# Convolution with features on partitions, x read also with channels first, relu on ScalarE, in a fused audio tower on one Trainium2 core

## The chip, the cores and the metric

The kernel runs on one core of one Trainium2 chip. A core has five engines that run beside each other and wait for one another by semaphores: PE (TensorE, matrix products), DVE (VectorE), ACT (ScalarE), POOL (GpSimd) and SP (SyncE), which here issues the loads and stores. The metric is the device time of one execution of the whole program in microseconds (us), as the median of the runs shown; less is better.

## The reference

What is computed, cut to what matters here. x has 16 sequences of 750 rows with 64 channels; after a convolution of 9 taps there are L = 742 tokens of F = 128 features. All numbers are float32.

```python
# tokens: convolution, scaled by the norm of its window, tanh, bias, relu
conv = conv1d(x, kernel)                                   # [16, 742, 128]
wsq = window_sum(sum(x*x, axis=-1), 9)
scale = where(sqrt(wsq) < 1, 1, 1 / (sqrt(wsq) + 1e-7))
h = relu(tanh(conv * scale * LAM) + bias)
# attention: gated delta rule over the tokens, here solved in blocks of 106 tokens
xn = layernorm(h)
q, k, v = [causal_conv4(xn @ W.T + b) for W, b in (q, k, v)]
q, k, v = l2norm(silu(q)), l2norm(silu(k)), silu(v)
alpha, beta = sigmoid(xn @ Wa.T), sigmoid(xn @ Wb.T)
S_t = alpha*(S - beta*(S k) k^T) + beta * v k^T;  o_t = S_t q      # scan over t
h = h + (rmsnorm(o) * silu(xn @ Wg.T)) @ Wo.T
# experts: each of 8 takes its best 1024 tokens
x2 = layernorm(h);  choose by softmax(x2 @ Wr)
h.scatter_add(weight * (gelu(x2[idx] @ W1) @ W2))
```

## The kernel before

The program has two phases, tokens_phase and experts_phase. Only the first is touched. It cuts the work into 28 parts ("halves"): four sequences (Q = 4) by one chunk of T = 106 tokens, so that a tile is 106 partitions by 4 x 128 features, or 128 features by 4 x 106 tokens (W = 424). Even and odd halves have their own set of buffers (q = 0 or 1) and their own four PSUM banks.

Each half goes through five stages, and each engine has one written list of the steps that it does in a slot. In slot s, half s loads x and does the convolution; half s-1 does its layernorm, the projections, the gates and the causal taps; half s-2 builds and inverts its triangular system (its first part: 16 x 16 blocks on DVE, by way of a DRAM zone through which the blocks are rearranged); half s-3 merges the blocks, solves, and updates the state; half s-4 norms the result, turns it and makes the routing logits. With at(step, s - k) in the lists, 32 slots run, the first four and the last four only partly filled. An engine does its list strictly in order, so a step that waits holds up all that stands behind it. Nothing but these lists sets the order.

Names used below, with the lines of the kernel before:

- load (310) reads x twice, the second time one row later, into the two halves of the channels of xin; turn_x (434) turns it to channels on partitions in four transposes, take_x (683) copies that to xT; convolve (451) makes 4 x 5 products with xT as the stationary operand and conv_w moving, 128 columns each, the result in tokens.
- squares (1316, POOL) and sum_squares (897, DVE), window (441, PE), window_sum (902, DVE), window_root (1322, POOL), window_inverse and window_scale (908, 913, DVE) make wcol, the scale of tanh (698, ACT). bias_tokens (1335, POOL) adds the bias, cut_tokens (1342, POOL) is the relu into hN. residue (1349, POOL) adds the output bias to hN.
- count_x (927) and moments_x (932) take the statistics of hN on DVE, spread_x and root_x (1357, 1353) the root on POOL, shift_x (937) the shift, norm_x (705, ACT) the layernorm.
- tap (977, DVE) is one of three multiply-adds for each of q, k and v: two inputs in SBUF, 128 x 424; first_tap (1408) is the fourth, on POOL. silu (678, ACT; a helper's line) stands behind them, and turn_k (511, PE) waits for silu of k.
- square_k (782, ACT), cut_k (1388, POOL), inverse_k, coefficients, system (993, 999, 1010, DVE) make the triangular system ua from products_kk. write_system (326, SP) sends it to the zone, read_blocks (335) fetches the blocks ub, cut_blocks (1056) to eights_right_sum (1164) invert them on DVE, write_inverse, read_inverse (343 to 353) bring them back as diag, and expand (1432, POOL) spreads them.
- invert_p, invert_xy (411, 569, PE), take_p (678, ACT) and merge_inv, merge_invT (1033, DVE) merge two levels of blocks; invert_p_last, take_p_last, invert_y_last and merge_last (1183) the last; solve (411) and updates (1190, the tile u) use the inverse.
- right_side (1026), outputs (1198), state (1205), gate_o (1223), residual (1232, the tile h2N), count_h2, moments_h2, shift_h2 (927, 932, 937) are further DVE steps; root_h2 (1353, POOL) lies between the last two, norm_h2 (833, ACT) behind them.

## Time and profile before

| | |
|---|---|
| median of 3 runs | 1330.32 us (1325.48 to 1333.56) |
| the profiled execution | 1332.53 us, of which the span of its instructions 1330.7 us |
| tokens phase | to about 1006.7 us of the span, when the first load of the experts phase is issued |
| busy over the span | PE 1039.3 us (78%), DVE 844.6 (63%), ACT 755.4 (57%), POOL 714.3 (54%) |
| granted PE clock | mean 0.882 of full speed |

The page of the profile gives each engine's busy time over the whole span, the span in 40 slices, the chain that ended last and the costliest groups of instructions; a line of a group names the line of the kernel, the engine, the operation, out<-in, the shape, how often, then the busy time in us and the mean ns of one, and the idle time before it with what ended it. The span has two halves with different limits, so its shares say little of the part that is changed: for this case the views that count are the timelines of single engines over one slot in the middle of the tokens phase, where the same slot comes back every 31.8 us.

### The profile page before, as it was taken

The page shows a single profiled execution, that of the slowest core. Times are in us where ns is not written, and L with a number is a line of the kernel's source. Part 1 is how long each engine was busy: PE and PEld are TensorE (multiplying, and loading weights), DVE is VectorE, ACT ScalarE, POOL GpSimd, SP SyncE. Part 2 cuts the span into 40 slices and gives each one's busy share as a digit, 9 for nine tenths or more (in the row PEclk, how much of TensorE's full clock was granted, in tenths as well). Part 3 has the DMA queues.
Part 4 walks back from the last instruction along what each step waited for, and adds up shares of the span by engine and source line. Part 5 has one row for each costly group of instructions (what it writes and reads, how often), then busy time and mean ns, then how long its engine had stood idle before and what let it go on. Part 6 is the DMA issues. An engine that isn't in the chain of part 4 may idle for free. (4 is left out here: it accounts for less than half of the span.)

```text
span 1330.7 us, 22819 instructions
## 1 busy us (share of the span) xinstructions
PE 1039.3 (78%) x7382; PEld 836.4 (63%) x7382; DVE 844.6 (63%) x2822; ACT 755.4 (57%) x1971; POOL 714.3 (54%) x816
## 2 busy tenths in 40 slices
PE   2689998998999999999999899898761113888983
PEld 2467777777777777777777777777641112565552
DVE  2357778778778888888787777877324874233120
ACT  2556777777777777777777777776341001433431
POOL 0455665656655666566565566664110005678875
PEclk9769999999999999999999999997655555888887
DMA  3000111111111111111111111110002001334332
GB/s 89 0 13 15 28 27 31 31 28 28 28 28 28 31 30 29 28 29 28 27 31 30 28 28 27 27 28 21 19 17 71 0 1 48 56 60 76 59 55 26
DMA packets 115064, 42.87 MB, mean 32 GB/s; under 512 B 70516, under 2 KB 112404, under 8 KB 114948
## 3 DMA queue, kind: packets, MB, share of 16 engines
q1 hardware_dynamic: 102772, 32.85, 10.3%
q0 software_dynamic: 11264, 8.40, 4.7%
q8 instruction: 59, 0.97, 0.3%
q14 instruction: 57, 0.47, 0.1%
q10 hardware_dynamic: 912, 0.19, 0.1%
HBM read 23.00 MB, written 18.40 MB: 31 GB/s over the span
## 5 line engine op out<-in xcount | busy, mean ns | idle before, releaser
L977 DVE SCALAR_TENSOR_TENSOR act<-lin,vec,act 128x424 f32<-128x424 f32 x252 | 199.5, 792 | 5.0
L451 PE MATMUL bank<-conv_w,xT 128*106 128x128 f32 (+1 forms) x1120 | 163.5, 289 | 0.0
L451 PEld LDWEIGHTS bank<-conv_w,xT 128*106 128x106 f32 (+1 forms) x1120 | 133.0, 172 | 27.1 <-issue 0.5
L1928 POOL DMA_INDIRECT xs<-x_rows,idx x64 | 62.6, 979 | 136.2 <-DVE idx L1877 117.0
L411 PE MATMUL bank<-inv,ua 106*106 106x64 f32 (+1 forms) x672 | 76.0, 259 | 58.8 <-DVE inv L1033 35.1
L1938 POOL DMA_INDIRECT out<-y,idx x64 | 100.7, 1573 | 32.3 <-issue 18.3
L411 PEld LDWEIGHTS bank<-inv,ua 106*106 106x106 f32 (+1 forms) x672 | 63.8, 162 | 74.2 <-DVE inv L1033 44.5
L1408 POOL TENSOR_SCALAR act<-lin,vec 128x424 f32<-128x424 f32 x84 | 72.9, 873 | 17.1 <-PE bank L411 9.7
L1681 PE MATMUL bank<-xsT,w1s 128*128 128x512 f32 x128 | 77.3, 746 | 3.8 <-ACT hid L1736 3.8
L1898 DVE TENSOR_TENSOR y<-bank,b2s 128x512 f32<-128x512 f32 x16 | 11.1, 692 | 106.7 <-PE bank L1690 94.1
L1456 POOL TENSOR_TENSOR ue<-u,dec 106x512 f32<-106x512 f32 x28 | 32.3, 1153 | 83.5 <-DVE u L1190 83.5
L411 PE MATMUL bank<-invT,ps 106*106 106x64 f32 (+1 forms) x672 | 73.2, 256 | 1.5 <-ACT ps L678 0.5
L411 PEld LDWEIGHTS bank<-invT,ps 106*106 106x106 f32 (+1 forms) x672 | 65.1, 168 | 7.2 <-ACT ps L678 6.8
L678 ACT ACTIVATE lin<-bank,vec 128x424 f32<-128x424 f32 x84 | 50.8, 604 | 32.2 <-PE bank L465 32.2
L1316 POOL TENSOR_TENSOR xsq<-xin 114x256 f32<-114x256 f32 x28 | 17.6, 629 | 95.3 <-DMA xin<-in_x 92.9
L678 ACT ACTIVATE ps<-bank 106x256 f32<-106x256 f32 (+1 forms) x84 | 32.0, 381 | 64.4 <-PE bank L411 63.8
L1719 ACT ACTIVATE found<-bank 128x432 f32<-128x432 f32 x16 | 7.6, 528 | 106.3 <-PE bank L1651 106.3
L833 ACT ACTIVATE x2N<-h2N,hshift,hroot 106x128 f32<-106x128 f32 x112 | 46.1, 482 | 38.2 <-DVE hshift L937 38.1
L411 PE MATMUL bank<-st,act 128*106 128x128 f32 x448 | 64.1, 289 | 1.7 <-DVE pt L1018 1.7
L411 PEld LDWEIGHTS bank<-st,act 128*106 128x106 f32 x448 | 56.8, 181 | 13.4 <-issue 9.2
L1388 POOL TENSOR_SCALAR kcut<-ksq 106x4 f32<-106x4 f32 x28 | 6.7, 240 | 101.2 <-ACT bank L782 101.2
L1690 PEld LDWEIGHTS bank<-w2s,hid 128*128 128x128 f32 x512 | 58.4, 192 | 3.8 <-issue 3.8
(236 smaller groups left out, 3054.3 us busy)
## 6 DMA issues: line engine op xcount, KB each, us to landing
x_rows<-x2N SPq DMA_DIRECT2D x28, 212.0 KB
out<-h2N SPq DMA_DIRECT2D x28, 212.0 KB
xin<-in_x SPq DMA_DIRECT2D x28, 114.0 KB
xin<-in_x SPq DMA_DIRECT2D x28, 113.0 KB
ub<-zone SPq DMA_DIRECT2D x28, 112.0 KB
zone<-ua SPq DMA_DIRECT2D x168, 4.0 KB
w1s<-in_w SPq DMA_DIRECT2D x8, 256.0 KB, 2.9
w2s<-in_w SPq DMA_DIRECT2D x8, 256.0 KB, 3.5
```

The source lines that it names most:

```text
L411: m = nc.tensor.matmul(dst(i), lhs(i), rhs_(i), start=True, stop=True)
L451: m = nc.tensor.matmul(pD(q, 0, i), xT[q][p0:128, i, tap:tap + T], conv_w[p0:128, k, :], start=(k == 0), stop=(k == 4))
L678: nc.scalar.activation(dst, src, fn, **kw).then_inc(S[done][q], 1)
L833: by_sequence("x2_done", q, lambda i: nc.scalar.activation(x2N[q][:, i, :], h2N[q][:, i, :], ACT.Identity, bias=hshift[q][:, i:i + 1], sca ...
L977: inc(nc.vector.scalar_tensor_tensor(tiles(act[j][q]), lin[j][q][:, :, k:k + T], v(V_CW + DW * j + k), tiles(act[j][q]), ALU.mult, ALU.add ...
L1316: inc(nc.gpsimd.tensor_tensor(xsq[q][:, :, :], xin[q][:, :, 0:CIN], xin[q][:, :, 0:CIN], ALU.mult), "xsq_done", q)
L1408: inc(nc.gpsimd.tensor_scalar(tiles(act[j][q]), lin[j][q][:, :, 0:T], v(V_CW + DW * j), v(V_CB + j), ALU.mult, ALU.add), "tap0_done", q)
L1456: inc(nc.gpsimd.tensor_tensor(tiles(ue[q], 128), tiles(u[q], 128), along(tiles(dec[q])[:, :, T - 1], 128), ALU.mult), "ue_done", q)
L1681: nc.tensor.matmul(banks[2 + f % 2][:, :], w1s[j][:, f * 128:(f + 1) * 128], xsT[j][:, h * 512:(h + 1) * 512], start=True, stop=True)\
L1690: m = nc.tensor.matmul(banks[4 + h][:, g * 128:(g + 1) * 128], hid[h * FC + f][:, g * 128:(g + 1) * 128], w2s[j][:, f, :], start=(f == 0), ...
L1928: nc.gpsimd.indirect_dma_start(xs[e % RING][:, g, :], None, x2_rows, bass.IndirectOffsetOnAxis(idx[:, e, g:g + 1], 0)).then_inc(gathered[e ...
L1938: nc.gpsimd.indirect_dma_start(rows, bass.IndirectOffsetOnAxis(idx[:, e, HALF_T * h + g:HALF_T * h + g + 1], 0), y[e % 2][h][:, g, :], Non ...
```

## The change

- x is also passed with its channels first (in_xt). A new step load_turned reads it straight into xT, in two DMAs of 64 partitions (the second one token later), and turn_x and take_x go away. load reads x once, for the squares alone.
- convolve uses conv_w as the stationary operand and xT moving: 5 products of 424 columns in place of 20 of 128 (each product is two passes in the trace, as before). The result has features on partitions; take_conv (ACT) copies it to cv, and turn_conv (PE) turns it to tokens in four transposes, from where tanh reads it.
- cut_tokens, the relu, goes from POOL to ACT.
- bias_gates waits for link_done (the copy of k's projection) in place of link_ready.
- The ACT table loads are left out in the first and the last slots, where nothing needs them; four in each full slot stay.
- The lists of all five engines are written in another order. Among it: count_x and moments_x stand at the end of the slot before; norm, counts and store of h2 one slot earlier; write_system and products_kq at the end of the slot before; right_side behind the first tap; residue one half later (s - 2) and before window_root; root_h2 behind bias_tokens.

Its core (the rest is the new order of the lists, and the argument x_turned passed down):

```diff
+        x_c = x_turned.rearrange("b c t -> c b t")
                 def load(h):
                     q, n, o, ch = part(h)
                     wait_prev("xsq_done", h)
-                    wait_prev("xT_ready", h)
+                    sp.dma_start(xin[q][:, :, :], x_t[bass.ds(ch * T, XS), bass.ds(o * 2 * Q + q * Q, Q), :])\
+                        .then_inc(S["xin_loaded"][q], 16)
+
+                def load_turned(h):
+                    q, n, o, ch = part(h)
+                    wait_prev("conv_ready", h)
                     for s in range(2):
-                        sp.dma_start(xin[q][0:XS - s, :, s * CIN:(s + 1) * CIN],
-                                     x_t[bass.ds(ch * T + s, XS - s), bass.ds(o * 2 * Q + q * Q, Q), :])\
-                            .then_inc(S["xin_loaded"][q], 16)
+                        sp.dma_start(xT[q][64 * s:64 * s + 64, :, :],
+                                     x_c[:, bass.ds(o * 2 * Q + q * Q, Q), bass.ds(ch * T + s, XR)])\
+                            .then_inc(S["xT_loaded"][q], 16)
...
                 def convolve(h):
                     q, n, _, _ = part(h)
-                    wait("xT_done", h)
+                    pe.wait_ge(S["xT_loaded"][q], 32 * n + 32)
+                    wait_prev("rhs_done", h)
+                    for k in range(5):
+                        p0 = 64 if k == 4 else 0
+                        tap = 2 * k if k < 4 else TAPS - 2
+                        m = nc.tensor.matmul(bank(q, 0)[:, 0:W], conv_w[p0:128, k, :], xT[q][p0:128, :, tap:tap + T],
+                                             start=(k == 0), stop=(k == 4))
+                    m.then_inc(S["conv_ready"][q], 1)
+
+                def turn_conv(h):
+                    q, n, _, _ = part(h)
+                    wait("cv_done", h)
                     for i in range(Q):
-                        for k in range(5):
-                            p0 = 64 if k == 4 else 0
-                            tap = 2 * k if k < 4 else TAPS - 2
-                            m = nc.tensor.matmul(pD(q, 0, i), xT[q][p0:128, i, tap:tap + T], conv_w[p0:128, k, :],
-                                                 start=(k == 0), stop=(k == 4))
-                    m.then_inc(S["conv_ready"][q], 1)
+                        m = nc.tensor.transpose(pD(q, 0, i), t(cv, q, i), c(IDENT, 128, 128))
+                    m.then_inc(S["convT_ready"][q], 1)
...
+                def take_conv(h):
+                    q, n, _, _ = part(h)
+                    wait("conv_ready", h)
+                    act_("cv_done", q, cv[q][:, :], bank(q, 0)[:, 0:W], ACT.Copy)
...
+                def cut_tokens(h):
+                    q, n, _, _ = part(h)
+                    wait("bias_done", h)
+                    wait_prev("xn_done", h)
+                    wait_prev("res_done", h)
+                    act_("relu_done", q, hN[q][:, :, :], th[q][:, :, :], ACT.Relu)
...
                 def bias_gates(h):
                     q, n, _, _ = part(h)
-                    wait("link_ready", h)
+                    wait("link_done", h)
...
-                    at(residue, s - 1)
+                    at(residue, s - 2)
```

What the new lists do is seen best in the instructions as they stand. DVE before, from outputs (oN) to residual (h2N): the nine taps (act<-lin,vec,act) stand in four groups with other steps between them.

```order
L1198 SCALAR_TENSOR_TENSOR oN<-bank,eg,oread 106x128 x4
L977 SCALAR_TENSOR_TENSOR act<-lin,vec,act 128x424 x3
L902 TENSOR_SCALAR wcol<-bank 106x4
L1216 SCALAR_TENSOR_TENSOR osq<-osq,qeps 106x4
L977 SCALAR_TENSOR_TENSOR act<-lin,vec,act 128x424
L1223 TENSOR_TENSOR xg<-bank,gate 128x424
L977 SCALAR_TENSOR_TENSOR act<-lin,vec,act 128x424 x2
L1205 SCALAR_TENSOR_TENSOR st<-st,eg,bank 128x128 x4
L908 RECIPROCAL wcol<-wcol 106x4
L913 TENSOR_SCALAR wcol<-wcol 106x4
L977 SCALAR_TENSOR_TENSOR act<-lin,vec,act 128x424 x3
L1232 SCALAR_TENSOR_TENSOR h2N<-bank,oroot,hb 106x128 x4
```

DVE now, from gates (gab) to moments_h2 (hmom), the same place in the slot (line numbers are those of the changed file).

```order
L1009 SCALAR_TENSOR_TENSOR gab<-zab,eab 106x8
L1245 TENSOR_TENSOR xg<-bank,gate 128x424
L999 SCALAR_TENSOR_TENSOR act<-lin,vec,act 128x424
L1238 SCALAR_TENSOR_TENSOR osq<-osq,qeps 106x4
L1048 SCALAR_TENSOR_TENSOR rhs<-bank,eg,vN 106x128 x4
L919 TENSOR_REDUCE ssq<-xsq 114x4
L999 SCALAR_TENSOR_TENSOR act<-lin,vec,act 128x424 x6
L924 TENSOR_SCALAR wcol<-bank 106x4
L1254 SCALAR_TENSOR_TENSOR h2N<-bank,oroot,hb 106x128 x4
L949 BN_STATS hstat<-h2N 106x6 x4
L954 BN_AGGR hmom<-hstat 106x2 x4
```

Six taps now follow one another directly between sum_squares (ssq) and window_sum (wcol); right_side (rhs) has come in before them, count_h2 and moments_h2 behind residual.

POOL before, from decayed_updates (ue) to decays (dec): residue (hb) is not in this stretch, it comes later, ahead of bias_tokens.

```order
L1456 TENSOR_TENSOR ue<-u,dec 106x512
L1316 TENSOR_TENSOR xsq<-xin 114x256
L1401 TENSOR_SCALAR qeps<-qsq 106x4
L1408 TENSOR_SCALAR act<-lin,vec 128x424
L1416 TENSOR_TENSOR gl<-cst,gab 106x424
L1408 TENSOR_SCALAR act<-lin,vec 128x424 x2
L1322 TENSOR_TENSOR wcol<-wcol,cst 106x4
L1329 TENSOR_SCALAR wcol<-wcol 106x4
L1353 TENSOR_TENSOR oroot<-osq,cst 106x4
L1432 TENSOR_TENSOR invT<-diag,cst 106x4x112
L1422 TENSOR_TENSOR dec<-dec,cst 106x424
```

POOL now, from the three first taps (act) to root_h2 (hroot).

```order
L1423 TENSOR_SCALAR act<-lin,vec 128x424 x3
L1431 TENSOR_TENSOR gl<-cst,gab 106x424
L1338 TENSOR_TENSOR xsq<-xin 114x256
L1368 TENSOR_TENSOR oroot<-osq,cst 106x4
L1364 TENSOR_TENSOR hb<-hN,row_b 106x512
L1457 COPY lin<-lin 128x4x3 x3
L1447 TENSOR_TENSOR invT<-diag,cst 106x4x112
L1344 TENSOR_TENSOR wcol<-wcol,cst 106x4
L1351 TENSOR_SCALAR wcol<-wcol 106x4
L1437 TENSOR_TENSOR dec<-dec,cst 106x424
L1403 TENSOR_SCALAR kcut<-ksq 106x4
L1357 TENSOR_TENSOR th<-th,row_b 106x512
```

Residue (hb), the halo copies (lin) and expand (invT) now stand between root_o (oroot) and window_root (wcol), which waits for window_sum on DVE; the relu (hN) is gone from POOL, and spread_h2 and root_h2 follow directly behind bias_tokens (th).

## Rows read from the trace of the kernel before

**Rows 1.** Tile hN over the run; busy time by stage (columns: engines, PEclk, DMA).

```profile
L1342 POOL TENSOR_SCALAR hN<-th x28: 1927/1937/1946, 36.7 to 897.1; 106x512 f32<-106x512 f32 x28
300.00:400.00 100.00, 91.13 (x717) 75.41 (x718) 80.08 (x266) 72.94 (x203) 60.57 (x74) 1.00 0.12 29
```

**Rows 2.** Timeline of DVE, one slot (start us, us, what, [idle before <-releaser]).

```profile
204.33 0.68 DVE L1190 TENSOR_TENSOR u<-bank,coef 106x512 f32<-106x512 f32 x1
...
222.28 1.13 DVE L1232 SCALAR_TENSOR_TENSOR h2N<-bank,oroot,hb 106x128 f32<-106x128 f32 x4 [0.28 <-PE bank L411]
224.54 0.18 DVE L993 RECIPROCAL kinv<-kcut 106x4 f32<-106x4 f32 x1 [1.13 <-POOL kcut L1388]
...
225.29 1.03 DVE L1010 SCALAR_TENSOR_TENSOR ua<-bank,coef,dec 106x106 f32<-106x106 f32 x4 [0.38 <-PE bank L411]
...
230.15 0.87 DVE L927 BATCH_NORM_STATS2 xstat<-hN 106x6 f32<-106x128 f32 x4 [1.46 <-POOL hN L1342]
...
231.66 0.43 DVE L1033 COPY_PREDICATED inv<-cst,bank 106x256 f32<-106x256 int32 x1
...
235.09 1.12 DVE L1026 SCALAR_TENSOR_TENSOR rhs<-bank,eg,vN 106x128 f32<-106x128 f32 x4
236.13 0.68 DVE L1190 TENSOR_TENSOR u<-bank,coef 106x512 f32<-106x512 f32 x1
```

**Rows 3.** Timeline of PE in the same slot.

```profile
208.39 0.88 PE L482 MATMUL bank<-xn,lin_w 128*128 128x424 f32 x2
...
214.21 5.77 PE L451 MATMUL bank<-conv_w,xT 128*106 128x128 f32 x40
...
229.53 0.91 PE L411 MATMUL bank<-invT,ps 106*106 106x64 f32 x8
```

**Rows 4.** Timelines of DVE and POOL in that slot, and the tap's group.

```profile
205.09 1.16 POOL L1456 TENSOR_TENSOR ue<-u,dec 106x512 f32<-106x512 f32 x1 [2.35 <-DVE u L1190]
205.40 0.87 DVE L1063 TENSOR_TENSOR prod<-nb 112x8 f32<-112x8 f32 x1
206.52 0.17 DVE L1078 TENSOR_TENSOR prod<-nb 112x8 f32<-112x8 f32 x1
218.42 0.98 POOL L1432 TENSOR_TENSOR invT<-diag,cst 106x448 f32<-106x448 f32 x1
219.36 1.49 POOL L1422 TENSOR_TENSOR dec<-dec,cst 106x424 f32<-106x424 f32 x1
220.02 1.29 DVE L977 SCALAR_TENSOR_TENSOR act<-lin,vec,act 128x424 f32<-128x424 f32 x1
221.35 0.66 DVE L977 SCALAR_TENSOR_TENSOR act<-lin,vec,act 128x424 f32<-128x424 f32 x1
L977 DVE SCALAR_TENSOR_TENSOR act<-lin,vec,act 128x424 f32<-128x424 f32 x252 | 199.5, 792 | 5.0
```

**Rows 5.** Timelines of ACT and POOL: tanh, the bias, a root.

```profile
224.38 1.13 ACT L698 ACTIVATE th<-bank,wcol 106x128 f32<-106x128 f32 x4
226.82 1.27 POOL L1335 TENSOR_TENSOR th<-th,row_b 106x512 f32<-106x512 f32 x1
230.52 1.03 POOL L1353 TENSOR_TENSOR hroot<-hmom,cst 106x4 f32<-106x4 f32 x1
```

**Rows 6.** Two gaps of PE with the same products behind them; PEclk behind the first.

```profile
94.93 1.68 PE L411 MATMUL bank<-inv,ua 106*106 106x64 f32 x8 [1.74 <-ACT inv L678]
158.65 0.96 PE L411 MATMUL bank<-inv,ua 106*106 106x64 f32 x8 [0.87 <-ACT inv L678]
95.00:99.00 4.00, 4.00 (x26) 4.00 (x26) 0.59 (x4) 3.35 (x21) 2.83 (x4) 0.58 0.00 0
```

**Rows 7.** One us in which the second read of x runs (last columns: DMA share, GB/s).

```profile
523.00:524.00 1.00, 1.00 (x11) 1.00 (x12) 0.97 (x2) 0.50 (x1) 0.93 (x1) 1.00 0.08 18
```

**Rows 8.** Timelines of POOL and of SP's queue: first squares, last store of h2.

```profile
24.86 0.61 POOL L1316 TENSOR_TENSOR xsq<-xin 114x256 f32<-114x256 f32 x1 [16.21 <-DMA xin<-in_x]
998.15 0.27 SPq L372 DMA_DIRECT2D out<-h2N  x1
```

More of the change, by code:

```diff
@@ L96, in constants, with tower @@
     return c
-def tower(nc, x, consts, vecs, rows, wconv, wlin, wab, bab, wr, w1, b1, w2, b2, slots, out, x2_rows, logits, zone, ranks):
+def tower(nc, x, x_turned, consts, vecs, rows, wconv, wlin, wab, bab, wr, w1, b1, w2, b2, slots, out, x2_rows, logits, zone, ranks):
     f32, bf16, i32, u32 = mybir.dt.float32, mybir.dt.bfloat16, mybir.dt.int32, mybir.dt.uint32
@@ L107, in tower @@
         wr_sb = ctx.enter_context(nc.sbuf_tensor("wr_sb", [128, E], f32))
-        tokens_phase(nc, banks, cst, wr_sb, x, consts, vecs, rows, wconv, wlin, wab, bab, wr, out, x2_rows,
+        tokens_phase(nc, banks, cst, wr_sb, x, x_turned, consts, vecs, rows, wconv, wlin, wab, bab, wr, out, x2_rows,
                      logits, zone, f32, i32, ACT, X)
@@ L111, in tower, with tokens_phase @@
                       f32, bf16, i32, u32, ACT, X)
-def tokens_phase(nc, banks, cst, wr_sb, x, consts, vecs, rows, wconv, wlin, wab, bab, wr, out, x2_rows,
+def tokens_phase(nc, banks, cst, wr_sb, x, x_turned, consts, vecs, rows, wconv, wlin, wab, bab, wr, out, x2_rows,
                  logits, zone, f32, i32, ACT, X):
@@ L136, in tokens_phase @@
         ab_b = sb("ab_b", [128, 2])
-        xin = pair("xin", [XS, Q, 2 * CIN])
+        xin = pair("xin", [XS, Q, CIN])
         xsq = pair("xsq", [XS, Q, CIN])
@@ L142, in tokens_phase @@
         wcol = pair("wcol", [T, Q])
+        cv = pair("cv", [128, W])
         th = pair("th", [T, Q, F])
@@ L671, in _ @@
                     at(lambda h: invert_p(h, 5), s - 2)
+                    at(products_kq, s - 1)
             @block.scalar
@@ L678, in act_ @@
                     nc.scalar.activation(dst, src, fn, **kw).then_inc(S[done][q], 1)
-                def take_x(h):
-                    q, n, _, _ = part(h)
-                    wait("xT_ready", h)
-                    act_("xT_done", q, xT[q][:, :, :],
-                         bank(q, 0)[:, 0:Q * XR].rearrange("p (i t) -> p i t", i=Q), ACT.Copy)
                 def by_sequence(done, q, work):
@@ L848, in _, with table @@
                 sc.wait_ge(weights_loaded, 16 * NW)
+                loaded = [SILU_SET]
                 nc.scalar.preload_act_table_set(SILU_SET)
+                def table(name, s, behind):
+                    if loaded[-1] != name and any(0 <= s - k < HALVES for k in behind):
+                        loaded.append(name)
+                        nc.scalar.preload_act_table_set(name)
                 sc.wait_ge(cleared, 11)
                 for s in range(SLOTS):
-                    at(lambda h: take_p(h, 5), s - 3)
+                    at(take_x2, s - 4)
+                    at(take_p_last, s - 3)
@@ L860, in _ @@
                     at(take_q, s - 1)
-                    at(take_x2, s - 4)
-                    at(take_read, s - 3)
+                    at(take_key, s - 1)
                     at(exp_gates, s - 1)
+                    at(take_v, s - 1)
                     at(log_gates, s - 1)
-                    at(take_key, s - 1)
-                    at(take_x, s)
+                    table(SILU_SET, s, [1])
+                    at(square_o, s - 3)
+                    at(take_gate, s - 1)
+                    table(LOG_SET, s, [1])
@@ L877, in _ @@
-                    at(exp_running, s - 1)
-                    nc.scalar.preload_act_table_set(SILU_SET)
+                    at(take_conv, s)
                     at(take_k, s - 1)
@@ L1250, in _ @@
                 for s in range(SLOTS):
-                    at(count_h2, s - 4)
-                    at(moments_h2, s - 4)
-                    at(count_x, s - 1)
-                    at(weights_of, s - 2)
-                    at(shift_h2, s - 4)
-                    at(lambda h: merge_inv(h, 5), s - 3)
-                    at(lambda h: merge_invT(h, 5), s - 3)
-                    at(moments_x, s - 1)
-                    at(merge_last, s - 3)
-                    at(shift_x, s - 1)
-                    at(right_side, s - 2)
+                    at(lambda h: merge_inv(h, 5), s - 3)
+                    at(lambda h: tap(h, 2, 3), s - 2)
+                    at(shift_x, s - 1)
+                    at(lambda h: merge_invT(h, 5), s - 3)
+                    at(merge_last, s - 3)
+                    at(weights_of, s - 2)
                     at(updates, s - 3)
@@ L1302, in _ @@
                     at(lambda h: merge_inv(h, 4), s - 2)
+                    at(shift_h2, s - 3)
                     at(lambda h: merge_invT(h, 4), s - 2)
+                    at(count_x, s)
+                    at(moments_x, s)
             @block.gpsimd
```

127 lines of the change are left out of this document (57 added, 70 removed).

## The prediction

> **What bounds the kernel now.** I read tile hN first, since it is written once per half: 28 times, from 36.7 to 897.1 us, so one slot lasts (897.1 - 36.7) / 27 = 31.87 us, and most of the tokens phase is 27 such periods [rows 1]. No engine fills it. Between 300 and 400 us PE is busy 91%, DVE 80%, ACT 73%, POOL 61%, at the full clock [rows 1]. So the question is which chain comes round once per slot. The timeline of DVE over one slot shows it, from one u (204.33) to the next (236.13), 31.80 us, in three parts [rows 2]:
>
> - S, from u to the end of h2N (222.28 + 1.13 = 223.41): 19.08 us, of which DVE waits 0.28. Nearly all is work in the order of its list.
> - From there to the end of ua (225.29 + 1.03 = 226.32): 2.91 us, with waits of 1.13 (for POOL's kcut) and 0.38, so 1.40 of work.
> - M, from there to the next u: 9.81 us, a chain through PE, ACT and DVE. PE ends its first merge product at 229.53 + 0.91 = 230.44 [rows 3], 4.12 after ua. DVE takes it only at 231.66 [rows 2], 5.34 after ua, because count_x (xstat) stands ahead in its list and waits 1.46 for POOL's relu. Then 4.47 to u.
>
> So S is limited by DVE's instructions, M by latency and one badly placed wait; PE has about 9% to spare.
>
> **What the change does to PE.** convolve takes 5.77 us in 40 passes of 128 columns [rows 3]. The nearest row for the new form is a projection of 424 columns, two passes, 0.88 [rows 3]: five make 5 x 0.88 = 4.4. By columns of the old form it would be 5.77 x 4240 / 5120 = 4.8. I take 4.4. turn_conv has as many transposes as turn_x had, so PE's work falls by 1.0 to 1.4 us of 0.911 x 31.87 = 29.0 per period. That sets a floor of some 28 us and is not itself a gain, as PE alone does not set the period.
>
> **What it does to S.** Count_x and moments_x leave M; the chain to the end of ua becomes one run of DVE work:
>
> - what is there now: 19.08 - 0.28 + 1.40 = 20.20;
> - right_side comes in before u's part ends: + 1.12 [rows 2];
> - count_h2 and moments_h2 come in behind residual: + 0.87 by the row of xstat, the same form [rows 2]; moments has no row here, I take 0.4 as an estimate between 0.17 (a small DVE instruction [rows 4]) and 0.87;
> - one tap moves out to the other side: - 0.66 [rows 4].
>
> That is 21.93. The waits of 1.13 and 0.38 go, since kcut and kk now have other DVE work ahead of them.
>
> Then the taps. POOL's list now has residue, the halo copies and expand beside the six taps. A tap alone takes 0.66; beside POOL's dec (219.36, 1.49 us) one took 1.29, and it ended with the hold, 0.46 after dec did [rows 4]. L1063, a small operation with two inputs in SBUF, took 0.87 beside ue and ended when ue did, where the same shape, L1078, takes 0.17 [rows 4]. So a POOL instruction holds such a DVE operation until it is over. Residue is a 106 x 512 addition like the bias, 1.27 [rows 5], expand 0.98 [rows 4]: up to 2.25 us of holds. The holds of today go: the nine taps average 0.792, 9 x (0.79 - 0.66) = 1.2 [rows 4]. Net + 1.05 at most, - 1.2 at least if none of the new ones falls on a tap. I take + 0.7, as a hold that begins within a tap costs only what is left of it. S becomes 22.65.
>
> The Trainium skill, "SBUF — State Buffer", section "SBUF: two separate sides", speaks against this order: GpSimd and a VectorE operation with two SBUF inputs share one pair of ports as an exclusive lock for a whole instruction, so a tap waits it out in full. The rows of L1063 agree (0.87 for 0.17); by the rule taken strictly the net hold would be 1.05 and the period some 0.35 longer than below, about 9 us in all.
>
> **What it does to M.** The wait of 1.46 for the relu leaves it. In its place merge products of PE stand behind shift_h2, which waits for root_h2, and that stands on POOL behind bias_tokens, which waits for tanh: 1.13 + 1.27 + 1.03 [rows 5] and two small steps and a merge, 4.65 in all from the end of window_scale. That stands about 1.4 before the end of ua, as many as system and its neighbours take, so PE's first merge ends some 0.75 later than now: 4.12 + 0.75 = 4.87 after ua. DVE then takes it at once. Behind it 4.47 is left today, and right_side, which stands there just ahead of u, is gone; I take 4.0 (3.5 to 4.47). M becomes 8.85.
>
> **Period.** 22.65 + 8.85 = 31.5, against 31.87: 0.37 saved, x 27 = 10 us. Bounds: 29.5 to 32.0, from the holds (- 1.2 to + 1.05) and the last stretch (3.5 to 4.47).
>
> **Start and end.** The first squares wait 16.21 us for x [rows 8], and the first relu comes at 36.7 [rows 1]. x's second read runs with a DMA share of 0.08 at 18 GB/s, that is on 0.08 x 16 = 1.3 engines [rows 7]; 113 rows x 4 x 64 x 4 bytes are 116 KB, 6.4 us at that speed. One such read and the turn through PE and ACT go: - 5, between - 0.8 (the relu alone, 1.94 on POOL [rows 1] against about 1.13 on ACT [rows 5]) and - 6.5. At the end the last h2 is stored at 998.15 [rows 8], 8.5 us before the phase ends; with norm, counts and store one slot earlier I take - 3, between 0 and - 5.
>
> **Edits with no cost of their own.** The dropped ACT table loads stand in slots where ACT is mostly idle. bias_gates waits for k's copy in place of k's projection, some 0.6 later; behind it on ACT stands little that DVE needs soon, and if that cover is gone it is up to 0.6 per period. The load stands behind store_logits on SP now, but many us ahead of the convolution. write_system goes to the end of the slot before; the zone's round trip is then needed in the next slot's cut, with about a microsecond to spare. take_conv is the copy that take_x was. ACT gains the relu, about 1.1 of 31.9 at 73% [rows 1].
>
> **The sum.** The profiled execution took 1332.53, 0.17% above the median: 1332.5 - 10 - 5 - 3 = 1314.5, so 1314 us.
>
> **Rivals.**
>
> A, faster: residue, the copies and expand miss the taps (POOL is then early, while right_side and ssq run). S is 21.93 - 1.2 = 20.75, the period 29.6, still above PE's 28. 2.3 x 27 = 62, with 8 from the ends 1262. For it: POOL is idle 39% and could be early. Against it: the six taps stand in one row just where POOL's list has these steps. 23%.
>
> B, slower: the clock. Conv, turn_x and projections now fill PE between DVE's taps; in the new order PE does the short convolution (4.4) and then waits in turn_k for silu of k behind the five to six taps: 6 x 0.66 + 2.25 of holds + the silu, against conv and the window, which leaves PE idle for 1.1 to 2.3 us. Behind a gap of 1.74 eight products took 1.68, behind one of 0.87 they took 0.96, and the clock granted behind the longer was 0.58 over 4 us, so mostly 1.2 GHz instead of 2.4 [rows 6]. If each slot has such a drop, 4 x (1 - 0.58) = 1.7 us of PE's work is lost in it; what lands in M's chain, one or two blocks of + 0.7, decides. It is slower than before from 0.67 us per period on (0.37 saved and 8 / 27 = 0.3 from the ends). At + 1.0 over my 31.5 the time is 1314 + 27 = 1341, and more, to about 1400, if the clock stays low for half a slot. For it: the gap lies on the wrong side of 0.87. Against it: the phase of today runs at 1.00 between 300 and 400 with its own gaps of 9% in all [rows 1]. 25%.
>
> C, slower too: the turned reads go at 18 GB/s like today's second read [rows 7]: two of 6.3 us each, 12.6 behind one another, against about 9 that SP's order gives them, 3.6 to 4 more per period, about 1430. For it: no row shows a read of this shape. 4%.
> The Trainium skill, "DMA: Bandwidth & Descriptors", section "Why a DMA increments its semaphore by 16 and not by 1", has the number of DMA engines as the largest up to 16 that divides the slowest dimension: 1 for 113 rows, 16 for 64 partitions. The share of 0.08 agrees for 113 rows; by the rule C would not occur.
>
> D: the change doesn't do what it says, the convolution is no shorter (5.77 again). It runs beside the taps, off the loop, so the time would be my forecast's. It has no chance of its own.
>
> **How the numbers follow.** My forecast 45% (1300 to 1328), A 23% (1245 to 1295), B 25% (1335 to 1400), C 4%, something else 3%. From 1250 to 1370 lie all of the first, some four fifths of A and of B, so 8 in 10. A measurement tells about 0.5%, 6.7 us: faster is below 1323.7, slower above 1337. Of my own case about three quarters lie below that line, with A 0.57; most of B, C and the rest are slower, 0.26; the rest, 0.17, is within.
>
> **What would show it.** Tile hN's mean period: 31.5, against 29.6 for A and 32.5 for B. In DVE's timeline, the taps beside residue and expand: two or three of over 1 us, or all at 0.66 (A). From the end of ua to u: 8.85, with PE's wait for shift_h2 in it. PE's idle time before turn_k, and the clock and the length of blocks of eight behind it: 0.96 or 1.68. The arrival of xT before the convolution, or PE waiting for it (C). The first hN at about 32 in place of 36.7. I am wrong if the period falls below 30.5, or if PE waits elsewhere than named.

## The result: 3.2% less time, where 1.2% was forecast

The changed kernel takes 1287.2 us (median of 4 runs, 1280.4 to 1290.9), the kernel before 1329.9 on the same chip: a ratio of 0.9675, 95% interval 0.9625 to 0.9725. The forecast was 1314. The sign, the range (1250 to 1370) and most of the mechanism held; the gain is more than twice the one that was summed up, so the sum has terms of the wrong size, and one is missing.

The profiled execution of the changed kernel has a span of 1285.0 us, against 1330.7. First the tile hN over the run and one slot in the middle by engines, the changed kernel and then the kernel before (columns as in [rows 1]).

```profile
L685 ACT ACTIVATE hN<-th x28: 629/630/632, 30.7 to 858.3; 106x512 f32<-106x512 f32 x28
...
185.15:216.02 30.87, 27.44 (x202) 21.27 (x201) 25.43 (x84) 24.00 (x68) 17.59 (x23) 1.00 0.14 33
```

```profile
204.33:236.13 31.80, 28.94 (x230) 24.05 (x230) 25.39 (x84) 23.52 (x67) 19.71 (x24) 1.00 0.13 29
```

A slot fell from 31.80 to 30.87 us. DVE works as long as before, 25.43 for 25.39; what went is its idle time, from 6.4 to 5.4. PE lost 1.5 us of work. DVE's timeline in that slot and the run of six taps in the next, to be read against [rows 2, 4]:

```profile
185.15 0.69 DVE L1212 TENSOR_TENSOR u<-bank,coef 106x512 f32<-106x512 f32 x1 [0.71 <-PE bank L419]
...
202.23 1.12 DVE L1254 SCALAR_TENSOR_TENSOR h2N<-bank,oroot,hb 106x128 f32<-106x128 f32 x4
...
206.21 1.03 DVE L1032 SCALAR_TENSOR_TENSOR ua<-bank,coef,dec 106x106 f32<-106x106 f32 x4 [0.34 <-PE bank L419]
207.67 0.43 DVE L1055 COPY_PREDICATED inv<-cst,bank 106x256 f32<-106x256 int32 x1 [0.42 <-PE bank L419]
209.56 0.16 DVE L959 SCALAR_TENSOR_TENSOR hshift<-hmom,hroot 106x4 f32<-106x4 f32 x1 [1.46 <-POOL hroot L1368]
...
211.92 0.44 DVE L1055 COPY_PREDICATED inv<-cst,bank 106x256 f32<-106x256 int32 x1 [0.67 <-PE bank L419]
...
216.02 0.69 DVE L1212 TENSOR_TENSOR u<-bank,coef 106x512 f32<-106x512 f32 x1 [0.71 <-PE bank L419]
...
228.06 5.32 DVE L999 SCALAR_TENSOR_TENSOR act<-lin,vec,act 128x424 f32<-128x424 f32 x6
```

From u to the end of ua (206.21 + 1.03) it is 22.09 us, from there to the next u 8.78: the forecast had 22.65 and 8.85. The waits for kcut and for the relu are gone; in the second part DVE now waits 1.46 us for root_h2 ahead of shift_h2. PE and POOL beside the six taps:

```profile
228.40 4.00 PE L451 MATMUL bank<-xT,conv_w 128*128 128x424 f32 x10
233.46 0.65 PE L518 MATMUL bank<-cst,act 128*106 128x128 f32 x4 [1.06 <-ACT act L685]
```

```profile
227.83 1.27 POOL L1364 TENSOR_TENSOR hb<-hN,row_b 106x512 f32<-106x512 f32 x1
229.04 1.26 POOL L1457 COPY lin<-lin 128x12 f32<-128x12 f32 x3
230.27 1.39 POOL L1447 TENSOR_TENSOR invT<-diag,cst 106x448 f32<-106x448 f32 x1
```

The convolution takes 4.00 for 5.77 [rows 3], PE then idles 1.06 us for silu of k, and the turn behind it runs at full speed (the clock was 1.00 in the slot). Residue, the halo copies and expand do stand beside the taps.

By place, in the spans: the first relu comes 6.0 us earlier (30.7 for 36.7); the 27 periods to the last relu are 32.8 shorter, of which 27 x 0.93 = 25.1 by the steady slot and 7.7 in the first slots, which take 26.1, 28.3 and 30.5 us, against 31.7, 31.6 and 31.9; and from the last relu to the end it is 6.9 less. Together 45.7. Over all 27 periods the mean is 30.65.

### The profile page after: what moved, and what is told of

The parts are those of the page before. It is cut to its first block and busy times, and to the rows that moved or that the text cites. A ratio compares the mean times of both kernels' runs of the same rounds, so it can differ in the third digit from the quotient of the medians.

```text
span 1285.0 us, 21152 instructions
## 1 busy us (share of the span) xinstructions
PE 984.6 (77%) x6542; PEld 748.3 (58%) x6542; DVE 846.5 (66%) x2822; ACT 749.1 (58%) x1983; POOL 656.7 (51%) x788
## 5 line engine op out<-in xcount | busy, mean ns | idle before, releaser
L999 DVE SCALAR_TENSOR_TENSOR act<-lin,vec,act 128x424 f32<-128x424 f32 x252 | 208.2, 845 | 3.0
L1423 POOL TENSOR_SCALAR act<-lin,vec 128x424 f32<-128x424 f32 x84 | 64.7, 779 | 117.7 <-PE bank L419 99.8
L451 PE MATMUL bank<-xT,conv_w 128*128 128x424 f32 x280 | 114.1, 544 | 0.0
L685 ACT ACTIVATE act<-act 128x424 f32<-128x424 f32 x84 | 46.8, 557 | 72.0 <-DVE act L999 71.3
L419 PEld LDWEIGHTS bank<-inv,ua 106*106 106x106 f32 (+1 forms) x672 | 62.9, 160 | 32.8 <-DVE inv L1055 28.9
L1695 PE MATMUL bank<-xsT,w1s 128*128 128x512 f32 x128 | 74.6, 722 | 5.3 <-ACT hid L1750 5.3
L451 PEld LDWEIGHTS bank<-xT,conv_w 128*128 128x128 f32 x280 | 49.3, 192 | 46.5 <-issue 46.5
L419 PE MATMUL bank<-act 128*106 128x106 f32 x448 | 55.8, 269 | 6.4 <-ACT bank L795 5.2
L576 PE MATMUL bank<-ps,invT 106*106 106x64 f32 x448 | 53.4, 265 | 8.9 <-DVE invT L1055 8.0
L419 PE MATMUL bank<-st,act 128*106 128x128 f32 x448 | 60.2, 279 | 0.0
```

Of the source, the lines that this page charges most:

```text
L419: m = nc.tensor.matmul(dst(i), lhs(i), rhs_(i), start=True, stop=True)
L451: m = nc.tensor.matmul(bank(q, 0)[:, 0:W], conv_w[p0:128, k, :], xT[q][p0:128, :, tap:tap + T], start=(k == 0), stop=(k == 4))
L576: nc.tensor.matmul(half(q, 3, i), d(invT, q, i)[:, 0:T], blocks(d(ps, q, i), lev, 0), start=True, stop=True)
L685: nc.scalar.activation(dst, src, fn, **kw).then_inc(S[done][q], 1)
L999: inc(nc.vector.scalar_tensor_tensor(tiles(act[j][q]), lin[j][q][:, :, k:k + T], v(V_CW + DW * j + k), tiles(act[j][q]), ALU.mult, ALU.add ...
L1423: inc(nc.gpsimd.tensor_scalar(tiles(act[j][q]), lin[j][q][:, :, 0:T], v(V_CW + DW * j), v(V_CB + j), ALU.mult, ALU.add), "tap0_done", q)
```

## Experiments

Each experiment runs beside the kernel before on its chip, whose median was 1331 to 1334 there; so ratios are compared. The changed kernel has 0.9675.

**e_conv: the new convolution in the old order.**

```diff
-                    at(turn_x, s)
...
                     at(turn_k, s - 1)
+                    at(turn_conv, s)
...
-                    at(take_x, s)
...
+                    at(take_conv, s)
                     at(exp_running, s - 1)
```

The steps themselves are those of the changed kernel.

> The order of before with the new convolution alone (x turned read from in_xt, five products of 424 columns, the copy and four transposes); relu, table loads and all lists otherwise as before. Theory W: in the kernel before, PE has no gap between the turn of xn (204.90) and the end of project_out (222.25), so the convolution (5.77 us) and turn_x (0.55) lie on the path after all: kN on ACT waits for exp_running behind them, and DVE waits 0.28 and 1.13 for what follows. With some 2 us less on PE these two waits go: period 31.80 to 30.4 or 30.7, with the start 6 to 10 us shorter, about 1290 (1285 to 1300). Rival P, the prediction's step: the convolution runs beside the taps, off the loop, period still 31.8, only the start gains: about 1320 to 1324.

Measured: 1302.1 us, 0.975 (0.9695 to 0.9804), steady period 31.08. Between the two, nearer to W. On DVE h2N no longer waits, and the wait for kcut fell from 1.13 to 0.77:

```profile
315.53 1.13 DVE L1238 SCALAR_TENSOR_TENSOR h2N<-bank,oroot,hb 106x128 f32<-106x128 f32 x4
317.43 0.18 DVE L999 RECIPROCAL kinv<-kcut 106x4 f32<-106x4 f32 x1 [0.77 <-POOL kcut L1394]
```

So in the old order the convolution does lie on the path: it stood in a stretch of PE without a gap, and kN on ACT waited behind it. Two single slots move the whole time as well, against each other: the third takes 42.5 us (before: 31.9), which is taken up with e_fill, and the one from the 26th u to the 27th takes 29.2 (before: 38.9), which is taken up with the end.

**e_relu: the relu on ACT in the old order.**

```diff
                     at(square_q, s - 1)
+                    at(cut_tokens, s)
...
                     at(bias_tokens, s)
-                    at(cut_tokens, s)
```

> The kernel before with the relu on ACT (behind square_q) instead of POOL, nothing else. Theory W: DVE's wait of 1.46 for the relu goes, the merge product that was done at 230.44 is taken at once instead of 231.66: period 31.80 to about 30.6, some 1297 (1293 to 1305). Rival: something else ends last in that stretch (the turn of the blocks, the roots on POOL), and the wait only changes its name: 1325 to 1330.

Measured: 1317.7 us, 0.9876 (0.9801 to 0.9951), steady period 31.18: half of what W expected. The wait for the relu was worth 0.62 of its 1.46 us. Here too the third slot is long, 37.9 us.

**e_both: both edits, old order.** The diffs of e_conv and e_relu together.

> Both of the two edits, in the order of before. If the two waits lie behind one another in the loop (theory W), the gains add: period about 29.3, some 1258 to 1268, and the new order of the lists in the changed kernel would cost time. If the order is what brings the gain (rival), this is 1310 to 1320, well above the changed kernel's 1287.

Measured: 1299.8 us, 0.9737 (0.9693 to 0.9781): hardly less than e_conv alone. As whole times the gains did not add, and the theory's 29.3 had priced both waits too high. In the slots they do add where PE keeps its clock: 31.80 - 0.72 - 0.62 = 30.46, and the shorter slots here take about 30.5. In the others DVE's h2N waits again, longer than before, for PE at half its clock. PE, DVE and a stretch of PE's clock (columns as in [rows 1]) in one slot:

```profile
309.31 1.10 PE L459 MATMUL bank<-cst,cv 128*106 128x128 f32 x4 [1.19 <-ACT cv L685]
310.20 0.91 PE L557 MATMUL bank<-cst,invT 106*106 106x106 f32 x4
310.90 1.86 PE L419 MATMUL bank<-lin_w,xg 128*106 128x128 f32 x8
```

```profile
312.81 1.12 DVE L1246 SCALAR_TENSOR_TENSOR h2N<-bank,oroot,hb 106x128 f32<-106x128 f32 x4 [1.52 <-PE bank L419]
```

```profile
310.00:312.00 2.00, 2.00 (x12) 2.00 (x11) 1.25 (x2) 1.99 (x6) 0.13 (x1) 0.50 0.14 42
```

Behind a gap of 1.19 us on PE the granted clock is 0.50, that is 1.2 instead of 2.4 GHz, and project_out takes 1.86. Not in every slot: at 278.85, behind a gap of the same 1.19, the same turn took 0.65, and e_conv has this gap of 1.19 with steady periods of 31.07 to 31.12. Here most periods alternate between about 30.5 and 30.9.

**e_fill: the same, with needless work on PE.** turn_k's transposes are done three times.

```diff
                     wait("edec_done", h)
-                    for i in range(Q):
+                    for i in list(range(Q)) * 3:
                         m = nc.tensor.transpose(pD(q, 0, i), t(act[1], q, i), c(IDENT, 128, 128))
```

> As e_both (old order, new convolution, relu on ACT), but turn_k's four transposes are done three times over, the same values into the same place: 1.0 us more of PE's work per slot, put where PE idles 1.19 us before turn_conv. In e_both the products behind that gap took 1.10 for 0.65 and 1.86 for 1.04 in a slot with the granted clock at 0.50, and DVE's h2N waited 1.52 for them. Clock theory (rival B of the prediction, in the old order): with the gap closed the drop goes, period 30.70 to about 29.9, 1300 to about 1278 (1270 to 1288), though PE does more. Rival: the gap and the clock have nothing to do with one another, and the added work is in the way or hidden: 1298 to 1315.

Measured: 1278.1 us, 0.9594 (0.9526 to 0.9661). More work on PE makes e_both faster by 1.5%, as the clock theory said. PE in a slot:

```profile
326.64 1.52 PE L518 MATMUL bank<-cst,act 128*106 128x128 f32 x12
328.48 0.65 PE L459 MATMUL bank<-cst,cv 128*106 128x128 f32 x4 [0.32 <-ACT cv L685]
```

The gap is 0.32, and all steady periods are 30.46, the sum of the two gains (the expectation had 29.9; the mean of e_both is 30.7). The larger part comes from the third slot: 42.7 us in e_both, 31.8 here. PE's clock there, e_both and then e_fill:

```profile
90.00:100.00 10.00, 9.47 (x53) 9.03 (x53) 3.18 (x13) 2.11 (x3) 1.09 (x2) 0.50 0.22 49
100.00:110.00 10.00, 9.51 (x45) 7.80 (x42) 5.28 (x17) 3.69 (x10) 2.58 (x7) 0.50 0.01 2
```

```profile
90.00:100.00 10.00, 8.86 (x80) 8.01 (x81) 5.86 (x21) 6.32 (x14) 3.53 (x7) 0.96 0.22 50
100.00:110.00 10.00, 9.82 (x50) 6.81 (x49) 8.32 (x28) 4.87 (x17) 4.23 (x7) 0.87 0.03 4
```

PE is 95% busy in e_both there, and stays at half its clock. This kernel keeps the old order, with both edits and the useless transposes, and its interval overlaps the changed kernel's (0.9625 to 0.9725). So what the new order of the lists gains over e_both, closing that one gap gains as well. In its steady slot the new order is even behind (30.87 for 30.46); it is ahead in the first slots, where its third relu comes at 85.0 us and that of e_fill at 90.9.

**e_resid: residue and the halo copies away from the taps** (changed kernel).

```diff
                     at(root_x, s - 1)
+                    at(behind_merge, s - 3)
+                    at(residue, s - 2)
+                    at(move_halo, s - 2)
                     at(decayed_updates, s - 3)
...
-                    at(residue, s - 2)
-                    at(move_halo, s - 2)
                     at(expand, s - 2)
```

Behind_merge is a wait of POOL for merge_invT of the level before.

> The changed kernel with residue and the halo copies moved on POOL from beside the six taps to behind the last merge of the level before (a wait on invT_done), where POOL is idle for 4.1 us. If POOL's operations hold taps on the path (theory H), their 1.27 and 0.5 to 1.2 come out of the run of six taps: period 30.87 to about 29.2, 1287 to about 1245. Rival: the taps' end is hidden up to the end of the convolution on PE, which waits only 1.06 for silu of k, so at most 1.06 is gained: 1258 to 1262. Second rival: holds are not on the path at all: 1284 to 1290.

Measured: 1267.3 us, 0.9487 (0.9439 to 0.9535), about 1.9% below the changed kernel; steady period 30.2. The six taps and PE's turn behind them:

```profile
321.95 4.59 DVE L999 SCALAR_TENSOR_TENSOR act<-lin,vec,act 128x424 f32<-128x424 f32 x6
```

```profile
326.61 0.65 PE L518 MATMUL bank<-cst,act 128*106 128x128 f32 x4 [0.33 <-ACT act L685]
```

The taps gave back 5.32 - 4.59 = 0.73, and the period 0.69. That is less than the 1.27 of residue alone; PE's gap shrank by the same 0.73, with 0.33 left, so the first rival's limit (1.06) was not reached, and neither was the theory's 1245.

**e_hold: one more such operation beside the taps** (changed kernel).

```diff
                     wait_prev("h2_done", h)
+                    wait_prev("hx_done", h)
+                    inc(nc.gpsimd.tensor_tensor(hx[q][:, :, :], hN[q][:, :, :], over(row_b[0:T, 1, :], F), ALU.add),
+                        "hx_done", q)
                     inc(nc.gpsimd.tensor_tensor(hb[q][:, :, :], hN[q][:, :, :], over(row_b[0:T, 1, :], F), ALU.add),
...
```

> The changed kernel with one more POOL addition of 106 x 512 (hN plus a row, into a buffer that nobody reads) directly ahead of residue, beside the six taps. POOL itself has 1.88 us of idle time behind. If a POOL instruction holds a tap for its whole length (the lock, full price): the six taps 5.33 to 6.6 us, period 30.87 to 32.1, 1287 to about 1320. If it costs the 0.6 or so that taking one of that size away gave back (0.74 for residue and copies in e_resid): period 31.4 to 31.6, 1302 to 1308. Rival: hidden, 1285 to 1290.

Measured: 1331.8 us, 1.0018 (0.9989 to 1.0047): 3.5% above the changed kernel, more than the full price, and the whole gain is gone.

```profile
335.20 6.22 DVE L1000 SCALAR_TENSOR_TENSOR act<-lin,vec,act 128x424 f32<-128x424 f32 x6
```

```profile
308.64 1.10 PE L519 MATMUL bank<-cst,act 128*106 128x128 f32 x4 [1.95 <-ACT act L686]
309.53 0.92 PE L558 MATMUL bank<-cst,invT 106*106 106x106 f32 x4
```

The hold itself costs 6.22 - 5.32 = 0.90 for an operation of 1.27. It also lengthens PE's gap from 1.06 to 1.95, and behind that the turn takes 1.10 in many slots: the granted clock is 0.57 from 308 to 312. Slots with the drop take up to 33.3 us (and one, from 477 us on, 38.6), those without 31.77, which is 0.90 above 30.87. So there are two prices in one: the hold, which is dearer than the 0.6 and cheaper than the 1.27 of the expectation, and the clock, which falls behind the longer gap.

**e_short: less work on PE** (changed kernel).

```diff
-                    for k in range(5):
+                    for k in (0, 4):
...
```

Three of the five products are left out, and with them a part of the convolution.

> The changed kernel with three of the five products of the convolution left out (part of the convolution is missing): 2.4 us less on PE per slot, PE's gap ahead of turn_k 1.06 to about 3.4. Clock theory: the granted clock falls behind the longer gap and PE's work behind it takes up to twice as long, the period grows by 0.5 to 1.5: 1300 to 1330, slower with less work. Rival: DVE's chain sets the time and the gap costs nothing: 1284 to 1290.

Measured: 1326.9 us, 0.9969 (0.9944 to 0.9993), 3% slower than the changed kernel with 2.1 us less work on PE per slot. PE, DVE and PE's clock:

```profile
305.82 1.10 PE L518 MATMUL bank<-cst,act 128*106 128x128 f32 x4 [3.19 <-ACT act L685]
...
309.12 1.57 PE L419 MATMUL bank<-inv,ua 106*106 106x64 f32 x8
```

```profile
311.71 1.03 DVE L1032 SCALAR_TENSOR_TENSOR ua<-bank,coef,dec 106x106 f32<-106x106 f32 x4 [1.66 <-PE bank L419]
```

```profile
306.00:308.00 2.00, 2.00 (x11) 2.00 (x11) 1.93 (x11) 1.11 (x3) 1.91 (x3) 0.50 0.01 3
308.00:310.00 2.00, 2.00 (x13) 2.00 (x11) 1.27 (x8) 1.31 (x9) 0.46 (x2) 0.50 0.12 28
```

The gap is 3.19, the clock 0.50 for four us behind it, and ua waits 1.66 for PE in place of 0.34. This is the prediction's rival B, made to happen: periods 31.9 to 33.4.

**e_long: more work on PE** (changed kernel): two of the five products are done twice.

```diff
-                    for k in range(5):
+                    for k, first, last in ((0, 1, 0), (1, 0, 1), (0, 1, 0), (1, 0, 0), (2, 0, 0), (3, 0, 0), (4, 0, 1)):
...
-                                             start=(k == 0), stop=(k == 4))
+                                             start=bool(first), stop=bool(last))
```

> The changed kernel with the first two of the five products of the convolution done twice (same result): 1.6 us more on PE per slot. If the convolution has slack only up to PE's wait of 1.06 for silu of k: period 30.87 to 31.4, 1287 to about 1301 (1296 to 1306). Rival (the prediction's: it runs beside the taps, off the loop): 1285 to 1290.

Measured: 1294.1 us, 0.9739 (0.9696 to 0.9782), steady period 30.92 for 30.87. Adding 1.4 us to the convolution costs 0.05 per slot; PE's gap ahead of turn_k disappears, and DVE gets a wait of 0.29 for kcut that it makes up in a shorter wait for root_h2 (1.18 for 1.46). So in the new order the convolution is off the loop, as the prediction said of it. Some 5 us of the profile's difference of 7.3 are in the first three slots (29.1, 28.9, 31.5).

**e_tables: the ACT table loads in all slots again** (changed kernel).

```diff
-                    if loaded[-1] != name and any(0 <= s - k < HALVES for k in behind):
+                    if loaded[-1] != name:
```

> The changed kernel with the ACT table loads in all slots again, the first and last four too. If they lie in idle time there (the prediction's step): 1284 to 1291, no change from 1287. Rival: the short first slots (26.1, 28.25, 30.5 against 30.87) and the short end come from them: 1293 to 1300.

Measured: 1290.0 us, 0.966 (0.9578 to 0.9742): no difference that these runs can tell. In the profile the first three slots are 29.0, 28.2 and 32.8, 5.2 us more than the changed kernel's; the interval is too wide to confirm that or rule it out.

**e_root: root_h2 ahead of the bias** (changed kernel).

```diff
-                    at(bias_tokens, s)
                     at(spread_h2, s - 3)
                     at(root_h2, s - 3)
+                    at(bias_tokens, s)
```

> The changed kernel with spread_h2 and root_h2 on POOL ahead of bias_tokens, where POOL idles 1.36 us, instead of behind it. DVE's shift_h2 waits 1.46 for it today, with merge_invT and PE's second merge product behind. Theory: PE's product starts 0.3 to 0.5 us earlier, period 30.87 to 30.45, 1287 to about 1276. Rival 1: that product then waits for its other input or for products_kq on PE: 1284 to 1290. Rival 2: the root holds coefficients and ua on DVE (two inputs in SBUF): 0.5 to 1.0 more per period, 1300 to 1314.

Measured: 1271.6 us, 0.9562 (0.9485 to 0.9639), steady period 30.36. DVE's two steps behind ua:

```profile
328.60 0.15 DVE L959 SCALAR_TENSOR_TENSOR hshift<-hmom,hroot 106x4 f32<-106x4 f32 x1
328.67 0.43 DVE L1055 COPY_PREDICATED invT<-cst,bank 106x256 f32<-106x256 int32 x1
...
331.99 0.44 DVE L1055 COPY_PREDICATED inv<-cst,bank 106x256 f32<-106x256 int32 x1 [1.29 <-PE bank L419]
```

The wait of 1.46 is gone, 0.51 of it reaches the period; the rest comes back as a longer wait for the next product (1.29 for 0.67) and a wait of 0.30 for the relu. Coefficients and ua are not held (0.16 and 1.03, as before the move). Over the steady slots that is some 12 us; the profile is 18.2 shorter, and 6.0 of it lies behind the last relu, where the slot from the 26th u to the 27th takes 31.4 us in place of 38.2.

**e_best: the two moves together**, and squares moved off the taps, with x loaded one slot ahead. The edit against e_resid's lists, without e_root's move:

```diff
+                at(load, 0)
                 for s in range(SLOTS):
...
-                    at(load, s)
+                    at(load, s + 1)
...
                     at(move_halo, s - 2)
+                    at(squares, s)
                     at(decayed_updates, s - 3)
...
                     at(log_decays, s - 1)
-                    at(squares, s)
                     at(root_o, s - 3)
```

> The changed kernel with e_resid's and e_root's moves, and x loaded one slot ahead, so that squares stands behind the halo copies on POOL, away from the taps and spread_o (a tap of 1.01 for 0.66, osq 0.57 for 0.15). If the three gains add (0.69 measured for e_resid, 0.45 and 0.4 to 0.7 estimated): period about 29.3, some 1245. If PE's wait for silu of k (0.33 left in e_resid) or another chain takes their place: 1258 to 1268.

Measured: 1246.5 us, 0.9353 (0.9285 to 0.9422). hN of this kernel:

```profile
L686 ACT ACTIVATE hN<-th x28: 629/631/632, 32.1 to 822.9; 106x512 f32<-106x512 f32 x28
```

The steady period is 29.22, and the gains add: 0.69 + 0.51 are 1.20 of the 1.65. The rest, 0.45, fits spread_o (osq), which falls from a mean of 0.567 to 0.150 now that squares stands elsewhere; the tap of 1.01 that the expectation also put down to squares stays (at 312.93, beside log_decays). It beats both kernels, the changed one by some 3.3%.

## Why the prediction was right in its mechanism and wrong in its size

**The bound** was read rightly: the period is DVE's run of work plus a chain of latencies. DVE's busy time per slot did not change (25.39 and 25.43) and its idle time did.

**The second part (M)** was right: 8.85 forecast, 8.78 measured, with the named wait in it. Its two stretches are right as well: 4.68 to the merge product of PE that DVE takes at 211.92, and 4.10 behind it, for 4.87 and 4.0.

**The first part (S)** was 0.56 too long, and the step that failed is the term of the holds. I took + 0.7 net, by counting today's holds on taps alone. The taps did get worse, as forecast. But POOL also held small DVE operations in the old order, which the new one sets free. The groups of DVE from 200 to 873 us show both (columns: count, busy us, mean ns, idle before); before, then after:

```profile
L977 DVE SCALAR_TENSOR_TENSOR act<-lin,vec,act 128x424 f32<-128x424 f32 x189 | 148.1, 784 | 3.7
...
L913 DVE TENSOR_SCALAR wcol<-wcol 106x4 f32<-106x4 f32 x21 | 14.0, 667 | 0.7
...
L968 DVE SCALAR_TENSOR_TENSOR eab<-zab 106x8 f32<-106x8 f32 x21 | 6.8, 326 | 0.0
...
L987 DVE SCALAR_TENSOR_TENSOR gab<-zab,eab 106x8 f32<-106x8 f32 x21 | 5.9, 282 | 0.0
...
L1216 DVE SCALAR_TENSOR_TENSOR osq<-osq,qeps 106x4 f32<-106x4 f32 x21 | 3.2, 153 | 0.0
```

```profile
L999 DVE SCALAR_TENSOR_TENSOR act<-lin,vec,act 128x424 f32<-128x424 f32 x194 | 161.3, 850 | 2.3
...
L1238 DVE SCALAR_TENSOR_TENSOR osq<-osq,qeps 106x4 f32<-106x4 f32 x21 | 11.9, 567 | 0.0
...
L935 DVE TENSOR_SCALAR wcol<-wcol 106x4 f32<-106x4 f32 x22 | 3.7, 170 | 0.8
...
L990 DVE SCALAR_TENSOR_TENSOR eab<-zab 106x8 f32<-106x8 f32 x22 | 3.5, 159 | 0.0
...
L1009 DVE SCALAR_TENSOR_TENSOR gab<-zab,eab 106x8 f32<-106x8 f32 x21 | 3.2, 153 | 0.0
```

Nine taps by 0.850 - 0.784 are + 0.59. The other four are 0.50 + 0.17 + 0.13 less and 0.41 more, - 0.38. By the lengths of the rows that is + 0.2 net in place of + 0.7. A hold on such a small operation, window_scale (wcol) in the kernel before, which ends at 219.43 when expand (218.42 + 0.98 = 219.40 [rows 4]) has just ended; and the first of the six taps in the changed kernel:

```profile
218.71 0.72 DVE L913 TENSOR_SCALAR wcol<-wcol 106x4 f32<-106x4 f32 x1
```

```profile
228.06 1.49 DVE L999 SCALAR_TENSOR_TENSOR act<-lin,vec,act 128x424 f32<-128x424 f32 x1
```

Read from the start of one instruction to the start of the next, in the two slots shown, S closes: 20.20 of today's work, + 2.24 for right_side, count_h2 and moments_h2 (2.39 forecast), - 0.57 for the tap that leaves (0.66), + 0.36 on taps, - 0.47 on small operations (in that slot L1144, 0.78 for 0.38, is held in place of eab and gab), and + 0.33 for the wait for PE ahead of ua, which I had let go and which stayed (0.34 of 0.38): 22.09. So the holds came to - 0.1 where I had + 0.7, and the wait that stayed gave 0.3 of it back. (21.93 + 0.7 is also 22.63, not 22.65, which changes nothing.) Over 27 slots the steady period gave 25.1 us where I had 10, 15 of the 27.7 by which the sum fell short of the profile's 45.7.

**The price of a hold.** The Trainium skill's rule of an exclusive lock ("SBUF — State Buffer", section "SBUF: two separate sides"), which I weighed against the order, has the later of the two wait for the whole instruction of the other. The taps agree in kind: the first of the six ends at 229.55, 0.45 behind residue (227.83 + 1.27), as the tap in [rows 4] did behind dec. What is lost is less than POOL's instruction is long, since a part of it is over when the tap begins: 0.90 of 1.27 in e_hold, 0.71 of the length, where my 1.9 (0.7 + 1.2) for 2.25 us of holds was 0.84. So my discount was not too large but too small, and the full price would have made the forecast worse. Nor does each POOL instruction hold: beside the halo copies (229.04 to 230.30) two taps take 0.66 each, and in the kernel before a tap at 216.21 takes 0.65 beside window_root (215.22 to 216.66). My price list was roughly right; the list of what is held today was short.

**Start and end.** The first relu moved by 6.0 where I had 5 (5.2 in e_conv). The missing term is the fill of the pipeline, a second step that failed: I let the first slots last as long as all others, which put their gain at nothing, and it is 7.7 us beyond the steady period. With few halves under way these slots follow, as I read it, the chain of one half (convolution, relu, tables, norm). The third relu comes at 100.0 us before, 92.1 in e_conv, 99.0 in e_relu (whose first comes 2.7 later), 89.3 in e_both, 85.0 in the changed kernel, and 90.8 in e_long, with 1.4 us more convolution. Kernels with the same first slot differ by up to 1.5 there (the first relu of e_both and e_fill, 31.5 and 33.1), so the relu alone shows no gain and the convolution does.

At the end it was 6.9 where I had 3. In both kernels the tokens phase ends with a wait of SP for all stores. Before, the last store of h2 stands last [rows 8], and the first load of the experts phase comes 8.57 us behind it, at 1006.72; in the changed kernel the store goes out at 947.10 and the logits are last:

```profile
955.50 0.85 SPq L367 DMA_DIRECT2D logits<-lg  x1
960.22 0.35 SPq L1613 DMA_DIRECT2D lgt<-logits  x1
```

From the last logits to that load it is 4.72 us, 8.88 before (997.84 to 1006.72): 4.2 saved by the reason that I gave, which had 3. Two parts were not in my sum: 2.5 from the last u to the last h2N (9.11 for 11.61) and 1.1 ahead of it; what shortens them stays open. The experts phase takes 0.8 more. e_conv, where h2 is not stored earlier, has the same 8.57 and gains its 9.3 elsewhere: from the 26th u to the 27th it takes 29.2 us, against 38.9 before and 38.2 in the changed kernel. PE's clock in that slot, before and in e_conv:

```profile
925.00:944.00 19.00, 18.39 (x99) 17.12 (x98) 5.80 (x24) 6.80 (x21) 2.64 (x6) 0.50 0.08 19
```

```profile
908.00:917.86 9.86, 9.30 (x92) 8.45 (x90) 5.86 (x24) 6.29 (x17) 3.29 (x7) 1.00 0.10 22
```

**"The convolution runs beside the taps, off the loop"** holds for the new order (e_long: 1.4 us more cost 0.05) and not for the old (e_conv: 0.72 per slot). In the old order PE had no gap from the turn of xn to project_out, which the reading of [rows 3] alone did not show. It did not hurt the sum, since the waits behind it were taken as gone; but it means that 0.72 of the slot's gain could be had by the convolution alone.

**Rivals.** A did not occur: the operations do fall on the taps, three of which take over 1 us (1.01, 1.49, 1.26), as forecast. B did not occur in the changed kernel, whose gap is 1.06, just under the 1.1 to 2.3 that I gave; but e_hold and e_short show it at gaps of 1.95 and 3.19, and e_both in part of its slots at 1.19 (in the old order, where e_conv has the same gap and no longer slots). Its price was rightly placed: a period of 31.9 to 33.4 in e_short, against the 32.5 named. So the changed kernel stands close to that edge: one more POOL addition takes its whole gain. C did not occur: the turned reads land in 3.7 us (median, the page's list of DMA issues).

**Edits at no cost.** The table loads: no difference in the whole time that e_tables can show. The others, among them bias_gates, the place of the load and write_system, were not tried singly.

## What to carry to other kernels

Before pricing what an order of instructions newly collides, list everything that collides today, the small operations too: a group's mean against its shortest row shows it. A gap on PE has a price of its own where the clock falls behind it, so an edit that shortens PE's work can lose time, and useless work in the gap can win it. And a pipeline of 28 halves and five stages has first and last slots of its own lengths (26.1 to 30.5 us, and 38.2, where the steady slot has 30.87): sum them up separately. A whole time mixes them: one slot at half the clock, 10 us, can hide a gain of 0.4 in each of 27.

## What was not expected of the hardware

Less work made the kernel slower (e_short, 1287 to 1327) and more made it faster (e_fill, 1300 to 1278), both by way of PE's granted clock. The Trainium skill, "TensorE: Matmul & The Clock Gate", section "HAM oscillation — how this bites in real kernels", tells of waits that recur in each iteration and bring the clock down each time; e_short's slots agree, with 0.50 for four us behind a gap of 3.19. What no run settles is why one gap of 1.19 is followed by the drop and the next one of 1.19 is not (e_both), so the length of the gap alone does not decide it; e_conv, with the same gap, keeps its period.

In the filling slots PE was 95% busy at half its clock for 20 us (e_both, 90 to 110 us, 0.50), where a variant with slightly more work was at 0.96 and 0.87 in the same stretches. The slot takes 11 us less there (31.8 for 42.7), more than any edit here gained in a steady slot, and the 38.9 and 29.2 us of the slot at the end are such a pair too. Why the clock stays low in one and not in the other is not shown.
